# One layer of a graph network: the nodes' destination share made once ahead of the loop, and a bias row that ScalarE copies

## The chip, the core and the metric

The kernel runs on one core of one Trainium2 chip. The core has TensorE (PE in the rows), VectorE (DVE), ScalarE (ACT), GpSimd (POOL) and SyncE (SP), which here only issues transfers; 16 DMA engines carry the transfers of all queues. The metric is the device time of one execution in microseconds, the median of three runs.

## The reference

`x` has 12,500 nodes of 64 numbers; there are 200,000 edges, sorted by destination, each with a source, a destination, 64 attributes and a distance. `ssp` is softplus minus ln 2.

```
nodes    = x[edges].reshape(E, 128)               # source's row, destination's row
gates    = (ssp(edge_attr @ We1 + be1) @ We2 + be2) * (1 - sigmoid(5 * (dist - 3.5)))
h        = ssp(nodes @ Wn1 + bn1) @ Wn2 + bn2     # Wn1 is 128x128, Wn2 is 128x64
messages = h * gates
sums     = zeros_like(x).at[dst].add(messages)
out      = layernorm(x + x + ssp(sums @ Ws1 + bs1) @ Ws2 + bs2)
```

The upper half of `Wn1` meets the source's row and the lower half the destination's. The kernel calls `x[dst] @ Wn1[64:]` the destination share.

## The kernel before

**Tiling.** The edges are cut into 391 quads of 512 (`NQ`). A quad has two halves of 256 edges, and since edges are sorted, the destinations of a half lie in a window of 64 nodes (`W`). Everything is float32 except the bias matmul.

**One quad.** GpSimd gathers the 512 source rows by four indirect transfers of 128 rows (L392) into `ga`, a ring of 16 quads. SyncE loads the edge attributes (`ea`), a table of the edges' places in their windows (`relb`) and the two windows of `x` (`xw`, four quads in the ring, 16 KB per window). TensorE turns `ea` and `ga` (L492, L494) into `ps_xe`, ScalarE copies that to `xe` (L729). TensorE turns the windows (L482), VectorE copies them (`xwT`, L944), TensorE multiplies them with the lower half of `Wn1` (L506), VectorE copies the result (`bw`, L952). `front` (L526, L512) makes the first layers: source rows by `Wn1`'s upper half, plus `bw` by the one-hot matrix `ohT` that VectorE makes from `relb` (`pick`, L935), and the edges' layer. ScalarE makes |z|, exp and ln (L737 to L752), VectorE adds them up (`hidden`, L965, L969). `mid` (L537, L539, L543) makes the second layers in one bank of 512 columns: L537 lays the bias rows down with a bfloat16 matmul whose stationary side is ones (three terms of the bias in three rows of `biasb`), the others add to it. VectorE multiplies by gate and cutoff (`message`, L976, L984). `back` (L555) sums messages by window with the one-hot `oh`, and `flush` (L1002) adds the sums to `acc`, which holds all nodes.

**The order.** It is written out by hand. In step s TensorE does front(s), the transposes of s+1, the window's transpose of s+3 and its share of s+2, back(s-3), mid(s-1). Every engine walks through the same steps and waits on counters. GpSimd's gather for quad q waits only until the transposes of quad q-16 are done (`xe_t`, at least q-15). Node work (the last formula) rides along from step 206 on: each group of 500 nodes takes eight steps; the last groups come behind the last quads. `general_step` is another branch, which these inputs do not take.

**The prologue.** SyncE loads the index rows; `src_rows` and `rel_rows` tell TensorE to turn them (L434), ScalarE copies them to `srcT`, `relT`, `cutT` (L672, L713, L718, L722). VectorE also zeroes `acc` (L887) and prepares biases (L891 to L911). `x` for the node work comes last by five transfers (L319), behind the first four quads' loads. The queue of SyncE is served in order.

## Time and profile before

| what | us |
|---|---|
| median of three runs (lowest, highest) | 2017.89 (2017.35, 2018.57) |
| the profiled execution's own time | 2017.24 |
| its span, first to last instruction | 2015.2 |
| TensorE busy (matmul) | 1867.2, 93% |
| GpSimd busy | 1485.7, 74% |
| VectorE busy | 1457.8, 72% |
| ScalarE busy | 1314.3, 65% |
| the chain that ended last | PE 64%, POOL 18%, issue 9% |

The page's busy tenths show all engines at an even height from the third slice to the last. The share of an engine is an average: what limits the kernel has to be read by stage, from the waits, and from whether an engine that is not busy was waiting for anything. The granted TensorE clock was 0.982 of full over the execution.

### The profile page before, as it was taken

How to read it: one execution, taken by the hardware profiler on the slowest of the kernel's cores; microseconds unless marked ns; L12 is line 12 of the kernel's file. 1: busy time of each engine (PE TensorE's matmuls, PEld its weight loads, DVE VectorE, ACT ScalarE, POOL GpSimd, SP SyncE). 2: the span in 40 equal slices, each digit the busy share in tenths (PEclk: the TensorE clock that was granted, in tenths of full speed). 3: DMA queues.
4: the chain of work that ended last, by engine and by line, in shares of the span. 5: the costliest groups of instructions: out<-in, count | busy, mean ns of one | idle time of the engine just before them, and what ended most of it. 6: DMA issues, size and time to landing. Idle time of an engine off the chain costs nothing.

```text
span 2015.2 us, 59246 instructions
## 1 busy us (share of the span) xinstructions
PE 1867.2 (93%) x17363; PEld 1452.6 (72%) x17559; DVE 1457.8 (72%) x4245; ACT 1314.3 (65%) x2929; POOL 1485.7 (74%) x1572
## 2 busy tenths in 40 slices
PE   2699999999999998999899999999999999999997
PEld 2577777777777776776677777777777777777775
DVE  6488888888877666766667677677767776777776
ACT  2466666666666666666667676766666666767675
POOL 6777777777777777777777777777777777777770
PEclk9899999999999999999999999999999999999998
DMA  5333333332333222322223233233333332333330
GB/s 123 93 72 69 72 67 71 67 71 66 73 66 67 66 69 62 70 67 65 66 65 72 64 74 66 67 73 68 71 68 72 69 70 65 69 72 71 69 70 22
DMA packets 252737, 139.95 MB, mean 69 GB/s; under 512 B 94796, under 2 KB 226393, under 8 KB 252588
## 3 DMA queue, kind: packets, MB, share of 16 engines
q1 hardware_dynamic: 198874, 85.72, 15.4%
q0 software_dynamic: 50048, 51.35, 14.7%
q8 instruction: 119, 1.95, 0.4%
q10 hardware_dynamic: 3666, 0.68, 0.2%
q14 instruction: 30, 0.25, 0.0%
HBM read 134.12 MB, written 3.47 MB: 68 GB/s over the span
## 4 chain that ended last, share of the span: by engine, by line
PE 64%; POOL 18%; issue 9%; ACT 2%; SPq 2%; DVE 2%; DMA 1%; ACTq 1%; DVEq 1%; POOLq 0%
POOL ga L392 18%; PE ps L526 15%; PE ps L539 12%; PE ps L543 7%; PE ps L512 5%; PE ps L506 5%; PE ps L492 5%; PE ps L555 5%; PE ps L494 3%; PE ps L564 2%; PE ps L537 2%; PE ps L482 1%; SPq L319 1%; PE ps L573 1%; DMA ga<-in_x_dram,srcT 1%
## 5 line engine op out<-in xcount | busy, mean ns | idle before, releaser
L392 POOL DMA_INDIRECT ga<-in_x_dram,srcT x1564 | 1484.7, 949 | 481.0 <-issue 469.2
L737 ACT ACTIVATE lg<-ps,bn1c 128x512 f32<-128x512 f32 x391 | 268.6, 687 | 619.5 <-PE ps L512 577.4
L539 PEld LDWEIGHTS ps<-wn,hid 128*128 128x128 f32 x3128 | 416.6, 194 | 10.2
L539 PE MATMUL ps<-wn,hid 128*128 128x64 f32 x3128 | 392.9, 269 | 31.2 <-issue 29.5
L965 DVE SCALAR_TENSOR_TENSOR hid<-ps,neg_b,lg 128x512 f32<-128x512 f32 x391 | 293.3, 750 | 49.2 <-ACT lg L752 25.5
L526 PE MATMUL ps<-xe,wn 64*128 64x256 f32 x1564 | 276.8, 431 | 24.6 <-DVE hid L969 15.3
L944 DVE COPY xwT<-ps 64x128 f32<-64x128 f32 x391 | 110.0, 281 | 253.9 <-PE ps L555 215.5
L1002 DVE TENSOR_TENSOR acc<-acc,ps 64x64 f32 x782 | 171.6, 219 | 143.2 <-issue 134.2
L543 PE MATMUL ps<-we,hid 128*128 128x128 f32 x1564 | 260.8, 289 | 0.0
L729 ACT COPY xe<-ps 128x512 f32<-128x512 f32 x391 | 229.5, 587 | 45.2 <-PE ps L494 44.5
L746 ACT ACTIVATE lg<-lg 128x512 f32<-128x512 f32 x391 | 253.7, 649 | 0.0
L750 ACT ACTIVATE lg<-lg 128x512 f32<-128x512 f32 x391 | 248.0, 634 | 0.0
L526 PE MATMUL ps<-ohT,bw 64*128 64x256 f32 x1564 | 236.0, 378 | 0.0
L492 PE MATMUL ps<-ident,ea 128*128 128x128 f32 x782 | 172.8, 303 | 42.9 <-DMA ga<-in_x_dram,srcT 29.0
L543 PEld LDWEIGHTS ps<-we,hid 128*128 128x128 f32 x1564 | 207.2, 193 | 0.0
L506 PE MATMUL ps<-wn,xwT 64*128 64x128 f32 x782 | 191.3, 325 | 4.1 <-DVE xwT L944 4.1
L935 DVE TENSOR_SCALAR ohT<-relb,iota_p 128x256 f32<-128x256 uint8 x391 | 144.6, 370 | 62.3 <-PE ps L512 60.4
L969 DVE SCALAR_TENSOR_TENSOR hid<-ps,neg_b,lg 128x256 f32<-128x256 f32 x391 | 185.7, 475 | 0.0
L739 ACT ACTIVATE lg<-ps,be1c 128x256 f32<-128x256 f32 x391 | 182.5, 467 | 0.0
L984 DVE TENSOR_TENSOR msg<-ps,gcut 128x256 f32<-128x256 f32 x391 | 165.9, 424 | 19.7
L555 PE MATMUL ps<-oh,msg 128*64 128x64 f32 x3128 | 177.5, 235 | 2.5 <-DVE acc L1002 2.5
L512 PE MATMUL ps<-xe,we 64*64 64x128 f32 x3128 | 179.3, 299 | 0.0
(120 smaller groups left out, 2301.5 us busy)
## 6 DMA issues: line engine op xcount, KB each, us to landing
ea<-in_edge_attr_dram SPq DMA_DIRECT2D x195, 256.0 KB
ga<-in_x_dram,srcT POOLq DMA_INDIRECT x1564
relb<-rel_tab SPq DMA_DIRECT2D x196, 64.0 KB
xw<-in_x_dram SPq DMA_DIRECT2D x782, 16.0 KB
xs<-in_x_dram SPq DMA_DIRECT2D x5, 625.0 KB
out_dram<-xs SPq DMA_DIRECT2D x25, 125.0 KB
rows_i<-in_dst_dram SPq DMA_DIRECT2D x1, 768.0 KB
rows_d<-in_edge_weight_dram SPq DMA_DIRECT2D x1, 768.0 KB
```

Of the source, the lines that this page charges most:

```text
L392: pool.indirect_dma_start(to[:, t % 2, t // 2, :], None, x, bass.IndirectOffsetOnAxis(ap=idx[:, t:t + 1], axis=0)).then_inc(done, 16)
L492: pe.transpose(ps_xe[:, k * P:(k + 1) * P], ea[:, u, k, :], ident[:, :])
L506: pe.matmul(ps_b, xwT[:, u % 2, :], wn1[0:D, 1, :], start=True, stop=True).then_inc(b_mm, 1)
L512: mm = pe.matmul(ps[k * D:(k + 1) * D, 2 * (u % 2) + j, PAIR:PAIR + P], we1[half, :], xe[half, slot, 0, k * P:(k + 1) * P], start=True, st ...
L526: pe.matmul(ps[:, 2 * (u % 2) + k, 0:PAIR], weights, rows, start=(end == 0), stop=(end == 1), skip_group_check=True)
L539: pe.matmul(hg[:, t * D:(t + 1) * D], hid[:, u % 2, t * P:(t + 1) * P], wn2[:, :], start=False, stop=False, skip_group_check=True)
L543: mm = pe.matmul(gates[:, :, j, :], hid[:, u % 2, QUAD + j * P:QUAD + (j + 1) * P], we2[:, :].rearrange("p (k d) -> p k d", k=2), start=Fa ...
L555: mm = pe.matmul(ps_s[k * D:(k + 1) * D, 0:W], msg[:, u % 2, 2 * k + j, :], oh[:, u, 2 * k + j, :], start=(j == 0), stop=(j == 1))
L737: act.activation(lg[:, u % 2, 0:QUAD].rearrange("p (k e) -> p k e", k=2), z[:, :, 0:PAIR], ACT.Abs, bias=bn1c[:, 0:1]).then_inc(n_abs, 1)
L746: act.activation(ln_n, ln_n, ACT.Exp, scale=-1.0).then_inc(n_exp, 1)
L750: act.activation(ln_n, ln_n, ACT.Ln, bias=1.0)
L965: dve.scalar_tensor_tensor(out=hid[:, u % 2, 0:QUAD].rearrange("p (k e) -> p k e", k=2), in0=ps[:, 2 * (u % 2):2 * (u % 2) + 2, 0:PAIR], s ...
```

## The change

- A table `b_tab` in memory gets all nodes' destination shares (12,500 x 128 floats) in the prologue: 25 groups of 500 nodes. For a group, TensorE turns `x` (two transposes), VectorE copies (`xT`), TensorE multiplies (four matmuls), ScalarE and VectorE copy half each (`share`, four groups in the ring), SyncE stores 125 rows of 2 KB.
- `x` is therefore loaded first of the large inputs, with a semaphore for each of its five transfers.
- In the loop, `bw` is loaded from `b_tab`, two windows of 64 rows by 512 bytes per quad (four transfers of 32 KB per pair), into a ring of eight. The windows' transposes, their matmuls and VectorE's two copies go.
- The bias matmul goes. ScalarE copies the row `bsum` into the bank (`fill`) behind its logarithms; two matmuls in the prologue open the banks for adding.
- `acc` is zeroed in three parts in the first three steps.
- `back` waits for one one-hot more.

```diff
+        b_tab = nc.dram_tensor("b_tab", (N, F), F32, kind="Internal").ap()
+        share = sb("share", [P, SHARES, 4, F])
-        xw = sb("xw", [P, RING, D])
-        bw = sb("bw", [P, RING, F])
+        bw = sb("bw", [P, BRING, F])
...
+            def load_bw(q, v, firsts):
+                if reached(q, BRING):
+                    sp.wait_ge(z_mm, q - (BRING - 2))
+                for n, first in enumerate(firsts):
+                    sp.dma_start(bw[n % 2 * W:(n % 2 + 1) * W, v + n // 2, :],
+                                 b_tab[bass.ds(first, W), :]).then_inc(s_bw[v], 16)
...
+            for n in range(NS):
+                load_x(n)
             for q in range(0, RING, 2):
                 load_ea(q, q)
...
+            for g in range(NG):
+                sp.wait_ge(sh_act, g + 1)
+                sp.wait_ge(sh_dve, g + 1)
+                sp.dma_start(b_tab[g * GN:(g + 1) * GN, :].rearrange("(p b) f -> p (b f)", b=4),
+                             share[0:PB, g % SHARES, :, :].rearrange("p b f -> p (b f)")).then_inc(sh_st[g % SHARES], 16)
+            for k in range(SHARES):
+                sp.wait_ge(sh_st[k], 16 * len(range(k, NG, SHARES)))
             sp.wait_ge(w_loaded, 16)
...
+            turn(0)
+            for g in range(NG):
+                if g + 1 < NG:
+                    turn(g + 1)
+                shares(g)
+            for g in range(2, RG):
                 transpose_rows(1, g, 1 + g)
...
-            def mid(q, u, hg, ring):
+            def mid(q, u, hg):
                 pe.wait_ge(hid_b, q + 1)
-                if reached(q, ring):
-                    pe.wait_ge(msg_b, q - (ring - 1))
-                pe.matmul(hg, ones_b[:, :], biasb[:, :], start=True, stop=False, skip_group_check=True)
+                pe.wait_ge(filled, q + 1)
...
-                if not known or s + 3 < NQ:
-                    window_turned((u + 3) % RING)
-                if not known or s + 2 < NQ:
-                    window_share(s + 2, (u + 2) % RING)
...
+            for g in range(NG):
+                act.wait_ge(sh_mm, g + 1)
+                if g >= SHARES:
+                    act.wait_ge(sh_st[g % SHARES], 16 * (g // SHARES))
+                act.copy(share[0:PB, g % SHARES, 0:4:2, :], ...).then_inc(sh_act, 1)
+            for g in range(2, RG):
+                tv, pv = evacuate_rows(relT, g, 1 + g)
...
+            def fill(q, hg, ring):
+                if reached(q, ring):
+                    act.wait_ge(msg_b, q - (ring - 1))
+                act.copy(hg, bsum[:, :, :, :].rearrange("p h k d -> p (h k d)")).then_inc(filled, 1)
...
             dve.tensor_copy(rows_f[0][0:RL, RG - 1, :], rows_i[0:RL, 0, RG - 1, :]).then_inc(src_rows, 1)
-            dve.memset(acc[:, :], 0.0).then_inc(acc_zeroed, 1)
+            turned(0)
+            for g in range(NG):
+                if g + 1 < NG:
+                    turned(g + 1)
+                dve.wait_ge(sh_mm, g + 1)
+                if g >= SHARES:
+                    dve.wait_ge(sh_st[g % SHARES], 16 * (g // SHARES))
+                dve.tensor_copy(share[0:PB, g % SHARES, 1:4:2, :], ...).then_inc(sh_dve, 1)
```

SyncE's queue at the start, before (`rows_d` are the distances, the second `rows_i` after them the rest of the sources; `flag_i` is the branch):

```order
L275 DMA rows_i<-in_dst_dram 128x3x512
L262 DMA rows_i<-in_dst_dram 6x512 [waits rows_filled]
L264 DMA rows_i<-in_dst_dram 1x256
L266 DMA rows_i<-in_dst_dram 1x4x64
L290 DMA ea<-in_edge_attr_dram 128x4x128 x2
L310 DMA rows_d<-in_edge_weight_dram 128x3x512
...
L312 DMA rows_i<-in_src_dram 128x2x512
...
L253 TENSOR_LOAD flag_i [waits flag_ready,rel_stored,w_loaded]
```

and after:

```order
L280 DMA rows_i<-in_dst_dram 128x3x512
L267 DMA rows_i<-in_dst_dram 6x512 [waits rows_filled]
L269 DMA rows_i<-in_dst_dram 1x256
L271 DMA rows_i<-in_dst_dram 1x4x64
L317 DMA xs<-in_x_dram 125x5x256 x5
L295 DMA ea<-in_edge_attr_dram 128x4x128 x2
L324 DMA rows_d<-in_edge_weight_dram 128x3x512
...
L326 DMA rows_i<-in_src_dram 128x2x512
...
L332 DMA b_tab<-share 125x512 [waits sh_dve,sh_act] x25
L258 TENSOR_LOAD flag_i [waits w_loaded,sh_st3,rel_stored,sh_st2,flag_ready,sh_st1,sh_st0]
```

The five loads of `x` moved ahead of the attributes, distances and the rest of the sources; 25 stores and the wait for them stand before the branch.

VectorE between those sources and the loop, before (L885 converts the rest of the sources, `ld_src1` is their arrival):

```order
L882 TENSOR_SCALAR flag_i<-flagf 1x1 [waits dve_chain]
L885 CAST rows_i<-rows_i 128x1024 [waits ld_src1]
L886 CAST rows_i<-rows_i 7x512
L887 MEMSET acc 128x12544
L891 TENSOR_SCALAR neg_b<-bn1c 128x1 [waits ld_w]
```

and after:

```order
L909 TENSOR_SCALAR flag_i<-flagf 1x1 [waits dve_chain]
L912 CAST rows_i<-rows_i 128x1024 [waits ld_src1]
L913 CAST rows_i<-rows_i 7x512
L919 COPY xT<-ps 128x250 [waits t_mm] x2
L928 COPY share<-ps 125x2x128 [waits sh_mm]
L919 COPY xT<-ps 128x250 [waits sh_mm,t_mm]
L928 COPY share<-ps 125x2x128 [waits sh_mm]
```

The share's copies stand behind the wait for the sources' arrival; the pattern goes on through 25 groups, and the bias preparation follows them.

TensorE in one step of the loop, before:

```order
L526 MATMUL ps<-xe,wn 128x256 [waits oht_b,b_e,hid_b,xe_e]
L526 MATMUL ps<-xe,wn 128x256
L526 MATMUL ps<-ohT,bw 128x256 x2
L512 MATMUL ps<-xe,we 64x128 x4
L492 MATMUL ps<-ident,ea 128x128 [waits s_ea0,flushed,s_ga9,b_e,xe_e,w_e,s_xw3]
L492 MATMUL ps<-ident,ea 128x128
L494 MATMUL ps<-ident,ga 128x128 x2
L482 MATMUL ps<-ident,xw 64x128
L506 MATMUL ps<-wn,xwT 128x128 [waits b_e,w_e]
L555 MATMUL ps<-oh,msg 64x64 [waits flushed,msg_b,oh_b]
L555 MATMUL ps<-oh,msg 64x64 x3
L537 MATMUL ps<-biasb,ones_b 128x512 [waits msg_b,hid_b]
```

and after:

```order
L549 MATMUL ps<-xe,wn 128x256
L549 MATMUL ps<-ohT,bw 128x256 x2
L534 MATMUL ps<-xe,we 64x128 x4
L524 MATMUL ps<-ident,ea 128x128 [waits xe_e,s_ga7,s_ea2]
L524 MATMUL ps<-ident,ea 128x128
L526 MATMUL ps<-ident,ga 128x128 x2
L577 MATMUL ps<-oh,msg 64x64 [waits flushed,msg_b,oh_b]
L577 MATMUL ps<-oh,msg 64x64 x3
L560 MATMUL ps<-wn,hid 128x64 [waits filled,hid_b]
L560 MATMUL ps<-wn,hid 128x64 x3
```

L482, L506 and L537 are gone, and front waits for a transfer (`s_bw`) where it waited for VectorE's copy (`b_e`).

## Rows read from the trace of the kernel before

**Rows 1.** Page, costliest groups: line, engine, out<-in, count; busy, mean ns; idle before

```profile
L392 POOL DMA_INDIRECT ga<-in_x_dram,srcT x1564 | 1484.7, 949 | 481.0 <-issue 469.2
...
L729 ACT COPY xe<-ps 128x512 f32<-128x512 f32 x391 | 229.5, 587 | 45.2 <-PE ps L494 44.5
```

**Rows 2.** Waits of POOL: line waited for: us in total, times, longest

```profile
POOL ga L392 <- issue: 469.2, 1540, 0.3
```

**Rows 3.** Busy time by stretch: PE, PEld, DVE, ACT, POOL, clock, DMA share, GB/s

```profile
300.00:400.00 100.00, 98.41 (x950) 76.24 (x961) 80.95 (x232) 68.94 (x152) 75.66 (x80) 1.00 0.31 70
600.00:800.00 200.00, 184.40 (x1773) 142.72 (x1792) 139.37 (x408) 131.13 (x285) 151.25 (x161) 1.00 0.29 66
```

**Rows 4.** Timeline of POOL: gather 68 (quad 17), and the last: start, us

```profile
94.67 0.94 POOL L392 DMA_INDIRECT ga<-in_x_dram,srcT  x1 [0.30 <-issue]
...
1966.47 0.94 POOL L392 DMA_INDIRECT ga<-in_x_dram,srcT  x1 [0.30 <-issue]
```

**Rows 5.** Chain of waits: start, us, what; gather to landing, then a step's pieces

```profile
799.84 4.01 DMA ga<-in_x_dram,srcT
...
1119.83 3.24 DMA ga<-in_x_dram,srcT
...
1973.99 0.11 PE ps L482
...
1978.59 0.11 PE ps L482
1978.69 0.42 PE ps L506 x2
...
1979.49 0.32 PE ps L537
```

**Rows 6.** Timeline of the end: last quad's transposes, last store

```profile
1987.01 0.44 PE L492 MATMUL ps<-ident,ea 128*128 128x128 f32 x2
...
2012.27 0.27 SPq L350 DMA_DIRECT2D out_dram<-xs  x1
```

**Rows 7.** Chain of waits: the loads of x on SyncE's queue, and what lands behind

```profile
36.33 0.48 SPq L319
...
52.18 7.53 SPq L319
...
66.46 7.47 DMA xw<-in_x_dram
```

**Rows 8.** Busy time by stretch: input loads, loads of x, last store

```profile
4.00:6.00 2.00, 1.10 (x4) 0.72 (x4) 0.48 (x5) 0.84 (x1) 0.00 (x0) 1.00 1.06 377
...
46.00:48.00 2.00, 0.00 (x0) 0.00 (x0) 0.00 (x0) 0.00 (x0) 1.70 (x2) 1.00 0.46 130
...
2013.50:2014.00 0.50, 0.00 (x0) 0.00 (x0) 0.00 (x0) 0.00 (x0) 0.00 (x0) 0.50 0.32 98
```

**Rows 9.** Page, DMA queues: packets, MB, share of 16 engines

```profile
q0 software_dynamic: 50048, 51.35, 14.7%
```

**Rows 10.** Timeline of the prologue, VectorE, ScalarE and TensorE

```profile
6.80 1.23 DVE L861 CAST rows_i<-rows_i 128x2048 f32<-128x2048 int32 x1 [2.29 <-DMA rows_i<-in_dst_dram]
...
20.77 10.51 DVE L887 MEMSET acc<- 128x12544 f32 x1 [2.56 <-issue]
20.80 0.94 POOL L392 DMA_INDIRECT ga<-in_x_dram,srcT  x1 [0.30 <-issue]
...
23.07 1.13 ACT L713 COPY relT<-ps 128x512 f32<-128x512 f32 x2 [0.29 <-PE ps L434]
...
35.56 0.43 DVE L903 COPY bsum<-brow 128x512 f32<-128x512 f32 x1
...
52.39 0.63 PE L492 MATMUL ps<-ident,ea 128*128 128x128 f32 x2
...
57.25 0.63 PE L494 MATMUL ps<-ident,ga 128*128 128x128 f32 x2
```

**Rows 11.** Busy time behind a wait of TensorE for a gather at 802.4 to 804.1

```profile
804.00:808.00 4.00, 3.91 (x22) 3.13 (x23) 1.01 (x4) 2.24 (x5) 3.09 (x4) 0.54 0.39 95
```

More of the change, by code:

```diff
@@ L436, in transpose_rows, with turn, shares @@
                 mm.then_inc(row_t, 1)
+            def turn(g):
+                pe.wait_ge(ld_x[g // GS], 16)
+                if g >= 2:
+                    pe.wait_ge(t_e, g - 1)
+                for h in range(2):
+                    mm = pe.transpose(ps_t[g % 2][:, h * PB:(h + 1) * PB],
+                                      xs[0:PB, 4 * g + 2 * h:4 * g + 2 * h + 2, :].rearrange("p c d -> p (c d)"),
+                                      ident[0:PB, 0:PB])
+                mm.then_inc(t_mm, 1)
+            def shares(g):
+                pe.wait_ge(t_e, g + 1)
+                if g >= 2:
+                    pe.wait_ge(sh_act, g - 1)
+                    pe.wait_ge(sh_dve, g - 1)
+                for h in range(2):
+                    for c in range(2):
+                        half = slice(c * D, (c + 1) * D)
+                        mm = pe.matmul(ps_sh[g % 2][:, c, h * F:(h + 1) * F], xT[half, g % 2, h, :], wn1[half, 1, :],
+                                       start=True, stop=True)
+                mm.then_inc(sh_mm, 1)
             pe.wait_ge(src_rows, 1)
@@ L462, in _ @@
             pe.wait_ge(ld_bd, 16 * 4)
-            pe.wait_ge(ld_wn, 64)
-            def window_landed(q, u):
-                pe.wait_ge(s_xw[u], per_ring(q, u, RING, 32))
-                if reached(q, 1):
-                    pe.wait_ge(w_e, q)
-                if isinstance(q, int) and 1 <= q < 3:
-                    pe.wait_ge(b_e, q)
-                elif reached(q, 2):
-                    pe.wait_ge(b_e, q - 1)
-                if reached(q, 7):
-                    pe.wait_ge(flushed, q - 6)
-                elif q >= 5:
-                    pe.wait_ge(oh_b, q - 4)
-            def window_turned(u):
-                pe.transpose(ps_w, xw[:, u, :], ident[:, :]).then_inc(w_t, 1)
+            for hg in ps_hg:
+                mm = pe.matmul(hg, ident[:, :], bsum[:, :, :, :].rearrange("p h k d -> p (h k d)"), start=True, stop=True)
+            mm.then_inc(hg_set, 1)
+            pe.wait_ge(sh_act, NG)
+            pe.wait_ge(sh_dve, NG)
             def transposes(q, v):
@@ L496, in transposes @@
                 mm.then_inc(xe_t, 1)
-            def window_share(q, u):
-                pe.wait_ge(w_e, q + 1)
-                if reached(q, 1):
-                    pe.wait_ge(b_e, q)
-                if isinstance(q, int) and q == NQ - 1:
-                    pe.wait_ge(flushed, q - 5)
-                pe.matmul(ps_b, xwT[:, u % 2, :], wn1[0:D, 1, :], start=True, stop=True).then_inc(b_mm, 1)
             def gates_in(u, slot):
@@ L514, in gates_in, with front @@
                 return mm
-            def front(q, u, node=None):
+            def front(q, v, node=None):
+                u, b = v % RING, v % BRING
                 pe.wait_ge(xe_e, q + 1)
@@ L524, in front @@
                         half = slice(k * D, (k + 1) * D)
-                        weights, rows = (wn1[half, 0, :], xe[half, u % 2, 1, :]) if end == 0 else (bw[half, u, :], ohT[half, u % 2, :])
+                        weights, rows = (wn1[half, 0, :], xe[half, u % 2, 1, :]) if end == 0 else (bw[half, b, :], ohT[half, u % 2, :])
                         pe.matmul(ps[:, 2 * (u % 2) + k, 0:PAIR], weights, rows,
@@ L548, in back @@
             def back(q, u):
-                pe.wait_ge(oh_b, q + 1)
+                pe.wait_ge(oh_b, q + 1 if isinstance(q, int) and q == NQ - 1 else q + 2)
                 pe.wait_ge(msg_b, q + 1)
@@ L629, in general_step @@
                 gates_in(u, 0).then_inc(z_mm, 1)
-                mid(q, u, ps_hg[0], 1)
+                mid(q, u, ps_hg[0])
                 with pe.Fori(0, SB // 2) as b:
@@ L1114, in _ @@
             with dve.If(general):
+                dve.memset(acc[:, :], 0.0).then_inc(acc_zeroed, 1)
+                dve.wait_ge(acc_zeroed, 1)
                 dve.memset(flagf[0:1, 1:2], 0.0).then_inc(g_src, 1)
@@ L1136, in _ @@
                 for s in range(RING):
+                    if s == 3:
+                        dve.wait_ge(acc_zeroed, 3)
                     fast_step(s, s)
-                dve.wait_ge(ld_x, 16 * NS)
+                    if s < 3:
+                        dve.memset(acc[:, s * ACC3:min((s + 1) * ACC3, SB * P)], 0.0).then_inc(acc_zeroed, 1)
                 with dve.Fori(1, NG + 1) as k:
```

125 lines of the change are left out of this document (46 added, 79 removed).

## Prediction

> **What bounds the kernel now.** I read the groups of instructions by line first. TensorE is busy 93% of the span, and one could stop there. But the line to look at is GpSimd's: 1564 gathers of 949 ns, and 481 us of idle time that is nearly all "issue" [rows 1]. The waits of GpSimd say it outright: before 1540 of 1564 gathers it waited for nothing, at most 0.3 us each [rows 2]. Busy and idle together are 1966 us: GpSimd issues gathers back to back from start to end, one every (1966.47 - 94.67) / (1563 - 68) = 1.252 us [rows 4], 5.01 us per quad. Only 16 quads of buffer stand between it and TensorE, and it was never held up by them.
>
> The stages then show TensorE catching up with it. TensorE's step takes 1978.59 - 1973.99 = 4.60 us without node work [rows 5], less than 5.01, so in 300 to 400 it is busy 98% (still behind, having started late) and in 600 to 800 only 92%, waiting for gathers [rows 3]. With node work it falls behind again: the last gather starts at 1966.5 and its data are there 3.2 to 4.0 us later [rows 5], say 1970.1, but TensorE turns them at 1987.0 [rows 4, 6]. So the end is made of GpSimd's 1966.5 us, a backlog of 16.9 us, and a tail of 2015.2 - 1987.0 = 28.2 us. Everything that takes work off TensorE can win the backlog and no more. What moves the end one to one is whatever stops GpSimd.
>
> **What the change takes out of the loop.** Per step 0.11 (L482), 0.42 (L506) and 0.32 us (L537) of TensorE's chain [rows 5], 0.85 us of 4.60, leaving 3.75 us. Over 391 steps that is 332 us of TensorE and, above 5.01 us per quad, worth nothing. Node work no longer makes it late, so the backlog goes: -16.9 us. The tail has one bias matmul less on its path, -0.3. VectorE loses two copies. ScalarE gets one copy of 512 columns per step; L729 has that size and takes 587 ns [rows 1], and its 1314.3 us busy (page) over 391 steps, 3.4 us, plus 0.6 make 4.0, below 5.01. It stands behind the logarithms, where VectorE's `hidden` (two instructions) has to run anyway before `mid`, so it hides in the tail too; without that cover it costs 0.6 once. Window loads double to 64 KB per quad, at a DMA share of 0.3, and are asked for about four steps ahead: nothing. Waiting one-hot earlier in `back`: VectorE makes it a step before, nothing. Without the prologue the span would be 1970.1 + 28.2 - 0.3 = 1998.0.
>
> **What the change puts into the prologue.** GpSimd starts quad 17 at 94.67 [rows 4], so its 16 quads of buffer are full four gathers earlier, at 89.7. Quad 17 needs the transposes of quad 1, which stand behind `front(0)`, and that needs the table's last store. Call the end of these transposes T; GpSimd then stands still for S = T - 94.7, and the end moves by S. In the kernel before T was 57.25 + 0.63 = 57.9 [rows 10].
>
> Step 1, the loads of `x`. They took from 36.33 to the landing of what was queued behind them, 66.46 + 7.47 = 73.93: 37.6 us, 7.5 us per 640 KB once the queue is full [rows 7], or 85 GB/s. The DMA share was then 0.46, of which the gathers' 14.7% [rows 9] leave 0.31, that is 5 of 16 engines [rows 8]. The last store of the output, also 125 rows, shows 0.32 [rows 8]. Distances, attributes and sources in 128 rows show 1.06 and 377 GB/s. The Trainium skill has the reason ("DMA: Bandwidth & Descriptors", on why a DMA increments its semaphore by 16): a transfer uses the largest number of engines up to 16 that divides the slowest dimension, 5 for 125 rows; it makes the same of the new stores, which no row shows; by it and by the output's row alike they get 5 engines, and if they had 16 this case would turn (first rival).
>
> In the new order `x` goes right behind the destinations, which landed by 6.80 [rows 10]. It ends at about 44, and on these five engines the attributes, distances and the rest of the sources wait behind it: 1.8 MB at 377 GB/s with the gathers' share is 5.6 us, and some 2 us for weights. The sources arrive at 52. VectorE waits for them before its first `xT` copy, so the whole table starts at 52, although `x` was there in parts. First store's data at 57 (two conversions, a copy, a round of matmuls, the share's copy and an issue, 0.4 to 1.2 us each; estimate).
>
> Step 2, the stores. 25 x 256 KB on five engines. One engine moves 377 / (1.06 x 16) = 22.2 GB/s in 2 KB rows read, and 98 / (0.32 x 16) = 19.1 GB/s in 1 KB rows stored [rows 8]. The new rows are 2 KB, so I take 22.2: 2.3 us per store, 2.7 while gathers take 14.7%. Bounds: 2.2 and 3.2. The engines' part of a group (about 2 us of matmuls, less on the others) is shorter, so stores set the pace. Gathers stop at 89.7: 12.1 stores by then, and 8.9 more until the twenty-first has landed, 8.9 x 2.3 = 20.5: 110.2. That frees the ring's place for the last group, whose copies end at 111.
>
> Step 3, what stands behind the last group on ScalarE and TensorE. The index rows from `relT`'s third group on, and the bias preparation, took from 23.07 to 35.99 [rows 10], 12.9 us. Two bank-opening matmuls of 512 columns: 1.9. First transposes to second transposes' end: 57.88 - 52.39 = 5.5. Together 20.3. The other path is four stores more (9.2), the relb and table loads of the first pair (five issues at 0.5 to 0.65, landing 2) and 3.7 us of front(0) and its followers: about 20. They tie; I take 21. T = 132, S = 37.3.
>
> `acc`'s zeroing of 10.51 us [rows 10] is now three pieces of 3.5 us in VectorE's first steps, with `hidden` queued behind each and TensorE's `front` two steps later behind that. Steps 1 to 4 so take about 5 to 6 us where GpSimd allows 5.01: 1 us, bounds 0 and 3. The Trainium skill ("SBUF — State Buffer", on who interferes with whom) says that a VectorE instruction in a two-port mode keeps GpSimd from writing descriptors; by it these 10.5 us would stop the gathers too. The trace disagrees for this instruction: beside the 10.51 us memset the gather took 0.94 us as always [rows 10].
>
> The clock. Behind a wait of 1.7 us at 802 to 804 TensorE's granted clock was 0.54 for 4 us [rows 11], that is mostly 1.2 GHz of 2.4. With 3.75 of 5.01 us busy such spells will be more frequent. They can't last beyond use: a slow step takes up to 7.5 us, TensorE is then busy throughout, and the 16 quads of buffer keep GpSimd going. But one such spell may hang over the tail: +1 (0 to 5).
>
> **Sum.** 1998.0 + 37.3 + 1 + 1 = 2037.3 us of span against 2015.2, +22.1. The profiled execution took 2017.24, 2.0 above its span, and the median of the runs is 0.65 above that: 2017.9 + 22.1 = **2040.0**.
>
> **Rivals.** (1) The stores are spread over 16 engines, or overlap so well that only the engines' 2 us per group count: T falls to 52 + 25 x 2 less what overlaps, about 100, S = 6, time 2009. For it: nothing shown; against: the output's stores of the same 125 rows. Faster.
> (2) The mechanism holds but is cheaper: sources at 46, stores at 2.2 and 2.5, and step 3 at 17. Then the last group ends at 102, T = 119, S = 24, 2026; with both paths of step 3 running beside the stores, T = 114 and 2021, no change. For it: PE and ScalarE could hide part of the rows' turning under slow stores, which the written order forbids but for one group.
> (3) The clock: TensorE swings so often that its average step is above 5.01 us in the node stage. A tenth of 375 quads at 7.5 us without catching up would be 38 x 2.5 = 94 us. Against it: it catches up 1.26 us at each fast step. With part of it left at the end, and stores at 3.2 us, 2055.
> (4) The memset stops gathers after all: +10.5, 2050.
> (5) TensorE is the bound and 332 us go: 1686. The gathers' waits exclude it [rows 2].
> Moving VectorE's wait would change little: `x` and the table together occupy five engines from 6 to about 119 without a real gap.
>
> **Chances.** Forecast 0.70, (1) 0.07, (2) 0.10 of which half within the bound, (3) 0.08, (4) 0.04, (5) 0.01. The upper end of the costs (sources at 56, stores 2.7 and 3.2) gives S = 50, 2053; the lower end 2026; reaching into the rivals, 2019 to 2055. What this kernel's measurement can tell is 0.2%, 4 us: faster 0.09, same 0.07, slower 0.84.
>
> **What would show it.** In the profile after: gathers begin at 6.5, stop near 90 after 64 or 68 of them, go on near 132, and from there are back to back at 1.252 us; their idle time names TensorE once with some 37 us. VectorE's first `xT` copy is near 52 behind the sources. 25 stores 2.2 to 3.2 us apart, DMA share near 0.45. TensorE is busy near 78% and its waits name the gathers in nearly every step; the last transposes come 3 to 4 us behind the last gather, and the tail is 27 to 33 us. The prediction is wrong if the stores come faster than 2 us apart, if the table is done before 100, if gathers stretch beyond 1.26 us in the loop, or if TensorE waits for `bw` in it.

## The result: slower, and the profile after

| | before | after |
|---|---|---|
| time, median (lowest to highest), us | 2017.83 (2015.78 to 2018.93) | 2036.12 (2032.88 to 2040.36) |
| span of the profiled execution, us | 2015.2 | 2032.2 |
| GpSimd's last gather starts, us | 1966.5 [rows 4] | 2000.5 |
| last quad's transposes start, us | 1987.0 [rows 6] | 2003.0 |
| TensorE busy; VectorE; ScalarE; GpSimd | 93%; 72%; 65%; 74% | 85%; 65%; 75%; 73% |

The ratio is 1.0095, with a 95% interval of 1.0083 to 1.0107. The change takes 139.5 us of busy time off TensorE (1867.2 to 1727.7) and makes the kernel 18 us slower. All of that can be read from GpSimd. First the groups of the page of after (line, engine, out<-in, count; busy, mean ns; idle before and its releaser):

```profile
L406 POOL DMA_INDIRECT ga<-in_x_dram,srcT x1564 | 1485.1, 950 | 514.6 <-issue 474.2
L524 PE MATMUL ps<-ident,ea 128*128 128x128 f32 x782 | 166.0, 294 | 221.5 <-issue 205.7
L779 ACT COPY ps<-bsum 128x512 f32<-128x512 f32 x391 | 231.8, 593 | 0.4 <-DVE msg L1002 0.4
```

The gathers cost what they cost before [rows 1], but GpSimd's idle time has grown by 33.6 us (481.0 to 514.6). TensorE now stands idle ahead of its first transposes of a quad (L524), 221.5 us in all. The new copy takes 593 ns, as L729 of before did (587 ns). The waits of GpSimd in after say what stopped it (waited for: us in total, times, longest):

```profile
POOL ga L406 <- PE ps L526: 35.5, 7, 32.3
```

Of the 35.5 us one wait alone is 32.3. The timeline of GpSimd in after shows where it stands, how little follows, and the last gather (start, us, what, idle before):

```profile
121.17 0.94 POOL L406 DMA_INDIRECT ga<-in_x_dram,srcT  x1 [32.25 <-PE ps L526]
142.55 0.94 POOL L406 DMA_INDIRECT ga<-in_x_dram,srcT  x1 [1.71 <-PE ps L526]
...
2000.47 0.95 POOL L406 DMA_INDIRECT ga<-in_x_dram,srcT  x1 [0.30 <-issue]
```

GpSimd stops at 88.9, with its 16 quads of buffer full, and waits for the transposes of quad 0 (L526). From 142 on it never stops again, so its last gather starts 34.0 us later than before. What follows that gather has become 17.0 us shorter: 2032.2 - 2000.5 = 31.7 us against 2015.2 - 1966.5 = 48.7. 34.0 - 17.0 = 17.0 us is the whole difference of the spans. The chain of waits of after tells what the 32 us are made of (start, us, what):

```profile
42.79 6.60 DMA rows_i<-in_src_dram
...
49.41 0.69 DVE rows_i L912
...
95.03 7.39 DMA b_tab<-share
...
102.51 0.37 ACT share L731
...
115.24 3.65 PE ps L511 x4
118.89 1.37 issue
120.27 0.41 PE ps L524 x2
...
125.24 3.21 DVE acc L1152
...
131.13 3.54 DVE acc L1152
```

The sources land at 49.4, the store that frees the ring's place for the last group lands at 102.4, the last group's copies end at 102.9, and the first transposes start 17.4 us later, behind the index rows, the bias rows and the two matmuls that open the banks (L511, four rows of the trace). The last two rows are the pieces of `acc`'s zeroing, now on the path. Stretches of after (busy of PE, PEld, DVE, ACT, POOL; clock, DMA share, GB/s):

```profile
40.00:50.00 10.00, 0.00 (x0) 0.00 (x0) 0.59 (x1) 0.00 (x0) 7.56 (x9) 1.00 0.64 193
...
100.00:110.00 10.00, 7.01 (x36) 5.60 (x35) 1.36 (x6) 6.34 (x9) 0.00 (x0) 1.00 0.31 121
...
1000.00:1900.00 900.00, 782.38 (x7442) 596.35 (x7441) 586.94 (x1597) 713.97 (x1582) 680.88 (x720) 0.99 0.32 75
...
2013.00:2032.00 19.00, 8.41 (x44) 7.31 (x44) 8.38 (x29) 3.93 (x12) 0.00 (x0) 0.50 0.04 13
```

With the gathers at rest (100 to 110) the stores alone show a DMA share of 0.31, five of 16 engines, and 121 GB/s. From 1000 to 1900 TensorE is busy 782.38 / 900 = 87% at a clock of 0.99. The last 19 us run at half the clock; the last 19 us of the kernel before show 0.67.

### The profile page after: what moved, and what is told of

Same layout as the page of the kernel before. It is cut to its first block, busy times and chain, and to the rows that moved or that the text cites. A ratio compares the mean times of both kernels' runs of the same rounds, so it can differ in the third digit from the quotient of the medians.

```text
span 2032.2 us, 54125 instructions
## 1 busy us (share of the span) xinstructions
PE 1727.7 (85%) x16249; PEld 1311.9 (65%) x16249; DVE 1313.0 (65%) x3506; ACT 1532.5 (75%) x3345; POOL 1486.0 (73%) x1572
## 4 chain that ended last, share of the span: by engine, by line
POOL 45%; PE 27%; issue 18%; DMA 3%; DVE 2%; SPq 2%; ACT 1%; DVEq 1%; ACTq 0%; POOLq 0%
POOL ga L406 45%; PE ps L549 7%; PE ps L560 7%; PE ps L564 3%; PE ps L524 2%; PE ps L534 2%; PE ps L577 2%; DMA b_tab<-share 2%; PE ps L526 1%; SPq L317 1%; PE ps L586 1%; DVE hid L987 0%; SPq L295 0%; DMA ga<-in_x_dram,srcT 0%; PE ps L595 0%
## 5 line engine op out<-in xcount | busy, mean ns | idle before, releaser
L406 POOL DMA_INDIRECT ga<-in_x_dram,srcT x1564 | 1485.1, 950 | 514.6 <-issue 474.2
L560 PE MATMUL ps<-wn,hid 128*128 128x64 f32 x3128 | 437.9, 284 | 13.5 <-DVE hid L987 10.6
L560 PEld LDWEIGHTS ps<-wn,hid 128*128 128x128 f32 x3128 | 383.5, 193 | 43.1 <-DVE hid L987 15.3
L524 PE MATMUL ps<-ident,ea 128*128 128x128 f32 x782 | 166.0, 294 | 221.5 <-issue 205.7
L549 PE MATMUL ps<-xe,wn 64*128 64x256 f32 x1564 | 286.0, 444 | 1.4 <-ACT xe L750 1.4
L975 DVE TENSOR_TENSOR oh<-ps,relT 128x256 f32<-128x256 f32 x391 | 164.3, 420 | 180.2 <-PE ps L577 175.1
L524 PEld LDWEIGHTS ps<-ident,ea 128*128 128x128 f32 x782 | 79.3, 142 | 303.2 <-issue 282.2
L564 PE MATMUL ps<-we,hid 128*128 128x128 f32 x1564 | 269.0, 296 | 0.0
L549 PE MATMUL ps<-ohT,bw 64*128 64x256 f32 x1564 | 244.2, 390 | 0.0
L779 ACT COPY ps<-bsum 128x512 f32<-128x512 f32 x391 | 231.8, 593 | 0.4 <-DVE msg L1002 0.4
L564 PEld LDWEIGHTS ps<-we,hid 128*128 128x128 f32 x1564 | 214.0, 199 | 0.0
```

The costliest lines, as they stand in the source:

```text
L406: pool.indirect_dma_start(to[:, t % 2, t // 2, :], None, x, bass.IndirectOffsetOnAxis(ap=idx[:, t:t + 1], axis=0)).then_inc(done, 16)
L524: pe.transpose(ps_xe[:, k * P:(k + 1) * P], ea[:, u, k, :], ident[:, :])
L549: pe.matmul(ps[:, 2 * (u % 2) + k, 0:PAIR], weights, rows, start=(end == 0), stop=(end == 1), skip_group_check=True)
L560: pe.matmul(hg[:, t * D:(t + 1) * D], hid[:, u % 2, t * P:(t + 1) * P], wn2[:, :], start=False, stop=False, skip_group_check=True)
L564: mm = pe.matmul(gates[:, :, j, :], hid[:, u % 2, QUAD + j * P:QUAD + (j + 1) * P], we2[:, :].rearrange("p (k d) -> p k d", k=2), start=Fa ...
L779: act.copy(hg, bsum[:, :, :, :].rearrange("p h k d -> p (h k d)")).then_inc(filled, 1)
```

## Experiments

The first question is whether the loss is the prologue and nothing else. The second is which steps of the prologue make it, and the third what the change does to the loop itself. Of each kernel the median is given with its ratio to the kernel before in the same comparison.

**The ScalarE copy without the table.** The kernel before, windows turned in the loop as there, with only the bias matmul replaced, and the bias rows and bank openings that go with it:

```diff
-                pe.matmul(hg, ones_b[:, :], biasb[:, :], start=True, stop=False, skip_group_check=True)
+                pe.wait_ge(filled, q + 1)
...
+                fill(q, ps_hg[u % 2], 2)
```

> The kernel before with one part of the change: ScalarE copies the bias row, the bias matmul goes; windows are turned in the loop as before. Theory (the end is GpSimd's 1966.5 us, then a backlog of TensorE, then a tail): TensorE's step falls by 0.32 us to 4.28 without and 4.8 with node work, below GpSimd's 5.01, so this part alone takes the whole backlog of 16.9 us: span 1998 to 2000, median 2001. Rival A (TensorE's work counts): 391 x 0.32 = 125 us, median 1893. Rival B (ScalarE's added copy of 0.6 us per step is late somewhere): 2018 or more.

Measured: 1998.3 us (1998.04 to 1999.16), ratio 0.9899 [0.9878, 0.992]: faster by 1.0%. The new copy on its page:

```profile
L757 ACT COPY ps<-bsum 128x512 f32<-128x512 f32 x391 | 233.8, 598 | 0.0
```

Its waits, GpSimd's and TensorE's:

```profile
POOL ga L389 <- PE ps L494: 3.4, 11, 0.3
...
PE ps L492 <- DMA ga<-in_x_dram,srcT: 74.0, 89, 2.0
```

And the line of the first transposes of each quad (duration ns min/median/max, first and last start):

```profile
L492 PE MATMUL ps<-ident,ea x782: 272/299/474, 48.7 to 1968.6; 128*128 128x128 f32 x196
```

GpSimd's gathers end at the time of before (1965.8), and the last transposes start at 1968.6 instead of 1987.0 [rows 6]. How much TensorE's step gives for that, a step without node work tells. In the chain of the kernel before (start, us, what):

```profile
155.56 0.41 PE ps L506 x2
...
156.36 0.32 PE ps L537
156.68 0.84 PE ps L539 x8
...
160.16 0.41 PE ps L506 x2
```

and in the chain of this kernel, where L537 is the second layer:

```profile
156.89 0.42 PE ps L506 x2
...
157.68 1.03 PE ps L537 x8
...
161.36 0.41 PE ps L506 x2
```

The step has come down from 4.60 to 4.47 us. The bias matmul's 0.32 us is gone, but the second layer's matmuls behind it take 1.03 us and no longer 0.84. So 0.13 us less per step, and not the 0.32 that was expected, is enough to clear the backlog, and everything more that the table takes off TensorE meets the gathers.

**The table with a ring of 32 quads.** The changed kernel with `ARING = 32`; `share` and the general path's scratch borrow other tiles for their memory, and the loop with node work is written out for steps that 32 doesn't divide. The prologue stays as it is.

> The changed kernel with a gather ring of 32 quads in place of 16 (share lies in the memory of acc, which is zeroed later); prologue as in the changed kernel. Theory (the slow-down is nothing but GpSimd standing still with a full ring from 89 to 121, moved one to one to the end): GpSimd goes on, TensorE starts at 121 with 25 quads waiting and catches up at about 1.1 us per quad; median 2036 less 35 = 2001. Rival (TensorE's late start costs by itself, or the loop is slower by the doubled window bytes or the clock): 2015 to 2036.

Measured: 2000.65 us (1998.92 to 2003.68), ratio 0.9913 [0.989, 0.9936]. The wait of 32.3 us is gone from its waits:

```profile
POOL ga L406 <- PE ps L526: 6.1, 20, 0.3
```

Its line of the first transposes:

```profile
L524 PE MATMUL ps<-ident,ea x782: 272/299/474, 121.6 to 1969.5; 128*128 128x128 f32 x196
```

The first transposes are as late as in the changed kernel (121.6 against 120.3), and yet the time falls by 35 us, because the gathers went on meanwhile (the last one starts at 1966.9, not 2000.5) and TensorE caught up. A late start of TensorE costs nothing by itself. What costs is that GpSimd runs out of buffer, and it costs one to one.

**The bias matmul back in the changed kernel.** The reverse of the first diff, on the changed kernel.

> The changed kernel with the bias matmul back in the loop and without ScalarE's copy: the table part of the change alone. Theory (TensorE at 4.3 and 4.8 us per quad is still faster than GpSimd's 5.01, only the prologue counts): the same as the changed kernel within 3 us, 2033 to 2039. Rival (the copy helps or costs in the loop): more than 5 us away on either side.

Measured: 2041.77 us (2040.36 to 2045.8), ratio 1.0112 [1.0085, 1.014], 5.6 us above the changed kernel. That is outside the expected range, on the side of the rival, though the ratios of the two kernels (1.0095 there) overlap within their intervals. GpSimd's waits for TensorE are 40.5 us in all, 5.0 more (35.3 the longest), and the last transposes start at 2010.0, 2.5 us behind the last gather at 2007.5, as in the changed kernel (2.5). So the matmul in the loop costs nothing there, and what is lost is lost in the prologue and the first steps. The first transposes start at 123.0 instead of 120.3. The three bias rows made behind the table (3.4 us in the chain) replace the two bank openings (3.65), and are not the reason: ahead of the first transposes TensorE stands 4.46 us on "issue" where the changed kernel has 1.37. Why was not followed, nor were the other 2.3 us of stops, nor the 3.5 us by which GpSimd is busy longer (1489.5 against 1486.0).

**The loads of `x` behind the source rows.** Only the order on SyncE's queue changes:

```diff
-            for n in range(NS):
-                load_x(n)
             for q in range(0, RING, 2):
...
             load_tail(src, rows_i[:, 0], ld_src[1])
+            for n in range(NS):
+                load_x(n)
```

> The changed kernel with the five loads of x behind the distances and the rest of the sources, so that VectorE is free at about 17 and not at 50. Theory (five DMA engines carry x and then the 25 stores without a gap, and that sets when the table is done): last store 1 to 5 us earlier, GpSimd still stands still for 27 to 31 us, median 2031 to 2035. Rival (the order of VectorE's wait is the cost, 32 us): GpSimd never stands still, median 2003.

Measured: 2025.8 us (2022.71 to 2026.77), ratio 1.0023 [1.0011, 1.0035]. That is 10 us less, beyond what either theory expected of it. Its chain of waits:

```profile
28.15 6.50 SPq L317
...
34.78 14.86 DMA b_tab<-share
```

And its waits of GpSimd:

```profile
POOL ga L406 <- PE ps L526: 26.6, 7, 22.5
```

The first groups are ready before `x` is in, and their stores queue on the five engines behind it; the first lands at 34.78 + 14.86 = 49.6 and the others follow 2.18 us apart, so the last group comes at 93.3 instead of 102.5. In the changed kernel the engines of `x` have a pause between what is loaded and the first store (issued at 52.6). The stretch from 48 to 53 in the changed kernel, and in this one:

```profile
48.00:53.00 5.00, 2.18 (x14) 1.63 (x16) 2.41 (x6) 0.37 (x1) 3.81 (x4) 1.00 0.15 31
```

```profile
48.00:53.00 5.00, 2.23 (x14) 1.61 (x16) 1.50 (x4) 0.75 (x2) 3.78 (x5) 1.00 0.42 145
```

A DMA share of 0.15 is what the gathers take by themselves (14.7% [rows 9]). The pause, 4 to 5 us, is about half of the 9.2 us by which the last group comes earlier; the rest was not followed.

**The stores in two pieces.** 125 rows are split into 112 and 13, `x` left alone:

```diff
-                sp.dma_start(b_tab[...], share[0:PB, ...]).then_inc(sh_st[g % SHARES], 16)
+                for p0, p1 in ((0, 112), (112, PB)):
+                    sp.dma_start(b_tab[...][p0:p1, :], share[p0:p1, ...]).then_inc(sh_st[g % SHARES], 16)
```

> The changed kernel with only the table's stores cut into 112 and 13 rows; x is loaded as in the changed kernel, so the sources still come near 49. Theory: groups go at 1.76 us from 52 on, the last is copied near 96 instead of 103, first transposes 17.5 us behind it, GpSimd stands still 6 to 7 us less: median 2028 to 2031. Rival (the stores were never the pace): 2036.

Measured: 2025.31 us (2023.88 to 2029.38), ratio 1.0032 [1.0016, 1.0047]. GpSimd's longest wait is 21.6 us (25.0 in all) against 32.3: 11 us gained where 5 to 8 were expected. The groups come 1.76 us apart from the first to the last, whose copy starts at 92.7 where 96 was expected: no copy waits for a store any more.

**Stores and loads in two pieces.** The same split for `load_x` too.

> The changed kernel with each load of x and each store of the table cut into 112 and 13 rows, the same bytes. Theory (125 rows go over 5 engines, 112 over 16): x is there by 20, sources by 25, groups then go at the engines' own pace of 1.76 us, last group at 70, first transposes near 88, GpSimd stands still for 0 to 2 us; median 2001 to 2005, faster than before. Rival (the stores' pace is memory's or the queue's, not the number of engines): 2 us per group stays, GpSimd stands still for 20 us or more, 2025 or more.

Measured: 2008.78 us (2008.23 to 2011.68), ratio 0.9951 [0.9935, 0.9968]. The chain of this kernel:

```profile
20.77 10.27 DMA rows_i<-in_src_dram
```

One stretch of it (columns as above):

```profile
80.00:100.00 20.00, 14.46 (x56) 8.75 (x56) 5.03 (x19) 7.51 (x13) 11.54 (x13) 0.50 0.25 52
```

And its waits of GpSimd:

```profile
POOL ga L408 <- PE ps L528: 14.8, 15, 5.1
```

The sources land at 31.0 (25 was expected) and from there the groups come 1.76 us apart, at the pace of TensorE, VectorE and ScalarE. 14.8 us of stops are left where 0 to 2 were expected: 5.1 before the first transposes, which start at 93.2 and not near 88, and 6.4 in three stops between 114 and 131. TensorE works at half its clock from 80 to 100, and the three zeroing pieces (3.17, 3.54 and 3.55 us in the chain) still stand in the first steps. The time missed the expectation by 4 to 7 us; how much of the stops the late sources, the clock and the zeroing each make was not tried apart.

**The zeroing of `acc` ahead of the sources.** VectorE writes the whole tile once, before it waits for the source rows, and not in its first steps:

```diff
+            dve.memset(acc[:, :], 0.0).then_inc(acc_zeroed, 1)
             dve.wait_ge(ld_src[1], 16 * 4)
...
                 for s in range(RING):
-                    if s == 3:
-                        dve.wait_ge(acc_zeroed, 3)
                     fast_step(s, s)
-                    if s < 3:
-                        dve.memset(acc[:, s * ACC3:min((s + 1) * ACC3, SB * P)], 0.0).then_inc(acc_zeroed, 1)
```

> The changed kernel with acc zeroed in one piece while VectorE waits for the sources (17 to 49 us), and not in three pieces in the first three steps. Theory: GpSimd's first stop of 32 us stays, the small later ones (3 us in all) go: 2 to 3 us faster than the changed kernel, 2033 to 2034. Rival (a memset of VectorE blocks GpSimd's descriptors): gathers between 17 and 49 us longer than 0.95 us, no gain or a loss.

Measured: 2033.3 us (2031.05 to 2036.96), ratio 1.0066 [1.0042, 1.0091], 2.8 us less than the changed kernel, but the ranges of the two overlap, and the last gather starts at 2000.4 as there (2000.5). Beyond the first stop (32.8 us here, 32.3 there) GpSimd waits 2.4 us instead of 3.2. So in these traces the pieces cost GpSimd under 1 us, and the rest of the 2.8 us is left open.

**All four together.** `x` behind the sources, both splits, the early zeroing.

> The changed kernel with x behind the sources, x and stores cut into 112 and 13 rows, acc zeroed early. Theory: x there by about 32, groups at 1.76 us from 20 on, last group at 64 to 68, first transposes at 82 to 86, before the gather ring is full at 89: GpSimd never stands still, the end is its 1967 us and the tail: median 1998 to 2002, the same as with ScalarE's fill alone (1998). Rival (a cost of the loop itself that the fill alone does not have: doubled window bytes, lower clock): 2005 or more.

Measured: 2014.25 us (2012.43 to 2015.56), ratio 0.9971 [0.9957, 0.9984]: over 12 us above the expectation. GpSimd waits for TensorE never more than 0.3 us. It is slow in another way. Its timeline beside VectorE's:

```profile
18.09 13.68 POOL L408 DMA_INDIRECT ga<-in_x_dram,srcT  x1 [0.30 <-issue]
...
19.90 10.51 DVE L913 MEMSET acc<- 128x12544 f32 x1 [2.56 <-issue]
...
30.34 0.62 DVE L915 CAST rows_i<-rows_i 128x1024 f32<-128x1024 int32 x1
30.89 0.40 DVE L916 CAST rows_i<-rows_i 7x512 f32<-7x512 int32 x1
...
32.08 0.94 POOL L408 DMA_INDIRECT ga<-in_x_dram,srcT  x1 [0.30 <-issue]
```

One gather takes 13.68 us instead of 0.94, and ends behind the zeroing and the casts. In the kernel with the early zeroing alone this did not happen; the same rows there:

```profile
19.72 10.51 DVE L911 MEMSET acc<- 128x12544 f32 x1 [2.56 <-issue]
...
20.40 0.95 POOL L406 DMA_INDIRECT ga<-in_x_dram,srcT  x1 [0.30 <-issue]
```

Nor did it happen in the kernel before [rows 10]. Two more kernels take the suspects apart.

**The zeroing in 25 pieces, in the table's loop.** Against the kernel with all four:

```diff
-            dve.memset(acc[:, :], 0.0).then_inc(acc_zeroed, 1)
...
+                dve.memset(acc[:, g * SB * P // NG:(g + 1) * SB * P // NG], 0.0).then_inc(acc_zeroed, 1)
```

> This is e7_best with one difference: acc is zeroed in 25 pieces of about 502 columns, one behind each group's copy in VectorE's table loop, where VectorE stood still 0.74 us and 0.17 us in each group of 1.76 us. A piece should take 10.51 us / 25 = 0.42 us. In e7_best one gather of GpSimd took 13.68 us where others take 0.94 us, and VectorE's memset of 10.51 us ran from 19.9 to 30.4 inside it. Theory M (that long memset is needed for the long gather): no gather beyond the first takes over 1.1 us, GpSimd never stands still for TensorE by more than 1 us, and the time is 2014.25 - 12.7 = 2001.5, with the sources no longer behind the memset perhaps less: 1998 to 2003. Theory Q (the x loads on 16 engines behind the source rows fill the queues, and the gather waits for that alone): a gather of 10 us or more stays at the same place, and the time is 2010 to 2015.

**The one zeroing, with `x` on five engines again.**

> This is e7_best with one difference: the x loads are in one piece of 125 rows again (five engines), behind the source rows; the stores are still split (112 and 13 rows), and the one memset of 10.51 us still stands ahead of the wait for the sources. Five x loads of 5.2 us or more each land by about 50, faster than five groups of 1.76 us need them, so the table should end at about 75 as in e7_best. Theory both (the long gather needs the memset and x on 16 engines together; e6_memset_early had the memset beside x loads on five engines and only gathers of 0.94 us): no long gather, 2014.25 - 12.7 = 2001.5, range 1998 to 2004. Theory memset alone, or order (the memset stretches a gather whenever the loads stand in this order): a gather of 10 us or more stays, 2011 to 2016.

Measured: with 25 pieces 2004.01 us (2001.69 to 2004.71), ratio 0.9918 [0.9905, 0.9932], 1 us above the expected range, and no gather longer than those that every kernel has; with `x` on five engines 2012.52 us (2011.66 to 2013.41), ratio 0.9964 [0.995, 0.9977], and the long gather again. The timeline of the kernel with `x` on five engines:

```profile
18.24 13.69 POOL L407 DMA_INDIRECT ga<-in_x_dram,srcT  x1 [0.30 <-issue]
...
20.06 10.51 DVE L912 MEMSET acc<- 128x12544 f32 x1 [2.56 <-issue]
...
31.04 0.40 DVE L915 CAST rows_i<-rows_i 7x512 f32<-7x512 int32 x1
```

So `x` on 16 engines is not needed for it. The long zeroing is, and so is the order of the loads: the theory "memset alone, or order" is the one that held, and of its halves the order, since the early zeroing alone did nothing. (The kernel with the early zeroing alone also has its stores in one piece, but the first store is issued at 33.6 here, when the long gather has ended.) Its reason is taken up in the last section.

What the long gather costs is less than its 12.7 us, because GpSimd would have had to stop anyway. With all four its first transposes start at 91.1, and with `x` on five engines at 97.8, both behind the 88.9 at which the buffer is full without a long gather. By the changed kernel's rows, where the gather went on 0.9 us behind the start of the transposes, that would have been a stop of about 3 and about 9.5 us (an estimate). It fits the difference between the kernel with all four and that with 25 pieces, whose first transposes start at 87.6: the last gather starts at 1980.8 against 1971.0, 9.8 us apart. In the kernel with `x` on five engines the time could not have told the theories apart, since 2001.5 was out of reach; the row of the gather does.

The best kernel of this group still stands 5.7 us above the ScalarE copy alone, with gathers of 947 ns in the median where that kernel has 944, and a busy GpSimd of 1490.0 us against 1485.0.

**The loop without GpSimd's bound.** Both kernels with three of the four gathers per quad; a quarter of the source rows of every quad is left zero, and the waits count three gathers.

> The kernel before with three of the four gathers of each quad (the fourth quarter of the source rows stays zero), so that GpSimd needs 3.75 us per quad and is no longer the bound; all else as before. Theory: TensorE sets the pace from end to end, 4.60 us per quad and 5.14 with node work: front(206) at 1018, last transposes near 1963, median 1990 to 1996, 25 us faster than before. Rival (GpSimd was not the bound): 2018.

> The changed kernel with three of the four gathers of each quad, as the kernel before it in this call. Theory: TensorE's shorter step now counts, 3.95 us per quad and about 4.5 with node work, from a start at 125: median 1790 to 1810, some 190 us (10%) faster than its counterpart. Rival (the shorter step is not real, ScalarE or VectorE is next late at about 4.6 us): 1950 or more.

Measured: 1993.53 us for the kernel before (1986.35 and 2000.71), 1792.27 us for the changed one (1792.1 and 1792.44), ratios to the kernel before 0.9869 [0.9777, 0.9961] and 0.8873 [0.884, 0.8905]. Both are as expected. The line of the first transposes with the matmuls of before:

```profile
L492 PE MATMUL ps<-ident,ea x782: 272/327/475, 53.0 to 1970.8; 128*128 128x128 f32 x196
```

The waits of GpSimd in the changed kernel with three gathers, and the same line there:

```profile
POOL ga L406 <- PE ps L526: 331.3, 372, 56.2
```

```profile
L524 PE MATMUL ps<-ident,ea x782: 272/327/473, 124.3 to 1761.4; 128*128 128x128 f32 x196
```

Now GpSimd waits for TensorE in 372 places, so TensorE is the bound in both. It makes 390 steps in 1970.8 - 53.0 = 1917.8 us with the matmuls of before, 4.92 us each, and in 1761.4 - 124.3 = 1637.1 us with those of after, 4.20 us each. The change does save 0.72 us per step, 281 us in all; the rows of the kernel before are those of its longer run, and by the shorter one, 14 us less, it would be 0.68. With four gathers per quad a step can't be shorter than 5.01 us, and none of it is seen.

## Why the prediction was right, point by point

**The bound.** That GpSimd issues back to back and the 332 us taken off TensorE are worth only the backlog was right: the backlog and tail came out 17.0 us shorter, against 16.9 + 0.3 - 1 = 16.2. The kernel with the ScalarE copy alone shows the same gain without the loss, the ring of 32 shows it with the table, and the two kernels with three gathers show that the saving exists. Its size was 0.72 us per step and not 0.85. A step without node work takes 3.95 us in the chain of after (the second layers at 146.73 and 150.68), and not 3.75: the forecast took the bias matmul's 0.32 us off whole, and the matmuls behind it have become 0.19 longer. TensorE, expected at 78%, is busy 85% of the span and 87% of the stage with node work.

**The stop of GpSimd.** Forecast 37.3 us, measured 32.25, plus 1.7 at 142.55 where the forecast had 1 for the zeroing. Its terms:

- The sources: 52 forecast, 49.4 measured (-2.6).
- From the sources to the first store: 5 forecast, 3.2 measured (49.4 to 52.6; -1.8).
- From the first store to the landing of the twenty-first: 53.2 forecast, 49.8 measured (52.6 to 102.4; -3.4), and the last group's copies behind it 0.5 instead of 0.8 (-0.3). Stores 2.7 and 2.3 us apart were forecast. Measured by ScalarE's copies into `share`, the first seven groups come 1.76 us apart, at the computing engines' pace, the next twelve 2.29 (62.65 to 90.17), while the gathers run, and the last four 2.0. The term was sized by 22.2 GB/s per engine from a row of loads [rows 8]; stores of these 2 KB rows ran at 121 / 5 = 24.2. Five engines was right, and so was the slowing by the gathers (2.29 / 2.0 is 14%, where 14.7% was taken).
- From the last group's copies to quad 0's second transposes' end: 15.5 forecast (21 less 5.5 from quad 0 to quad 1), 120.91 - 102.88 = 18.0 measured (+2.5). The two matmuls that open the banks took 3.65 us and not 1.9, and 1.37 us of issue follow. The other path, which was to tie with this one, did not bind: SyncE had issued the first pair's window loads by 115.4.

Together 8.1 less and 2.5 more give -5.6 at quad 0's transposes, where the forecast had 126.5 and the trace has 120.9. In the span the forecast is 5.1 us too high (2037.3 against 2032.2). The median of the runs lies 3.9 us above that span, where 2.7 had been assumed, and so the time misses by 3.9 only (2040.0 against 2036.1). That some terms cancel others is luck; each of them by itself is within 4 us. The profile also names quad 16's gather as the one that waits (for quad 0's transposes), where the prediction followed quad 17's. Both come to the same stop, since quad 17's gathers are due 5.01 us later and quad 1's transposes were forecast 5.5 us behind quad 0's.

**What was hidden.** The ScalarE copy, the doubled window loads and the earlier wait cost nothing in the loop, as said: no wait of TensorE for `bw` is among its waits, and the clock is 0.99 from 1000 to 1900. From 400 to 600 it is 0.95 and from 600 to 1000 it is 0.96, and the gathers went on all the same. The tail's clock was worth about the 1 us given to it: 29.2 us from the last transposes to the end, against 28.2 before. Rival 3 (the clock in the node stage) is refuted by that: from 142 on GpSimd never stopped. Rival 2, the same mechanism at a lower price, had the sign of the miss right (earlier sources, faster stores), but its stop of 24 us is further from the 32.25 than the forecast's.

**What was wrong.** "Moving VectorE's wait would change little: `x` and the table together occupy five engines from 6 to about 119 without a real gap" is refuted. The wait itself was not moved, but making the table's start independent of the sources, by their order on the queue, gave 10 us. There is a gap: from 48 to 53 only the gathers keep the DMA engines busy (a share of 0.15), and it makes about half of the gain. Rival 1 (stores on 16 engines) named the right lever: splitting the stores alone gave 11 us, and splitting both gave a kernel faster than before, at 2008.8. That this is the rival's 2009 is a coincidence, since the rival had only the stores on 16 engines, and that experiment gave 2025.3. Of the signs named in advance, one speaks against the prediction by its letter: the stores were not to come faster than 2 us apart, and the first seven groups come 1.76 apart, before the first copy has to wait for a store. TensorE's transposes also wait on "issue" 227 times and name the gathers only 19 times, where nearly every step was expected to name them.

**Rival 4**, the zeroing that stops gathers, did not show in the changed kernel. In two of the experiments a gather was stretched by 12.7 us (13.68 - 0.94) around the long zeroing. One pair of rows beside each other [rows 10] had looked like proof that this can't happen; it shows only that the zeroing alone doesn't do it.

## What to carry to other kernels

Find the engine that never waits, and ask of a change two things: does it take work from that engine, and does it ever make it run out of buffer. Work that is made once in a prologue costs as much as the bound engine's buffers don't cover of its length; here the cheap half of the change alone (1998.3 us) beats both kernels, and a deeper ring or a shorter prologue turns the whole change from 18 us lost to 9 to 17 us won. For transfers, look at how many engines a shape reaches: 125 rows on five engines against 112 + 13 was worth 11 us on the stores alone.

## What the hardware showed that was not expected

**A gather stretched by VectorE.** Every kernel has one long gather at the same place, of 2.97 us (2.04 in the kernel with 32 quads). In the changed kernel it stands beside VectorE's subtraction of two tiles in SBUF and the casts after it:

```profile
13.18 2.28 DVE L900 TENSOR_TENSOR rows_i<-rows_i,dmin 128x2048 f32<-128x2048 f32 x1
15.50 1.30 DVE L904 CAST rel_u<-rows_i 128x1024 uint8<-128x1024 f32 x2
...
13.34 2.97 POOL L406 DMA_INDIRECT ga<-in_x_dram,srcT  x1 [0.30 <-issue]
```

In the kernel with 25 zeroing pieces a gather beside the casts of the sources took 1.28 us:

```profile
16.67 1.28 POOL L408 DMA_INDIRECT ga<-in_x_dram,srcT  x1 [0.30 <-issue]
...
17.15 0.67 DVE L914 CAST rows_i<-rows_i 128x1024 f32<-128x1024 int32 x1
```

The zeroing itself stretches none: eight gathers of 0.94 to 0.95 us fit beside it in the kernel that only moved it. In the two kernels with the gather of 13.7 us, it begins 1.8 us ahead of the zeroing, so the zeroing can't have stopped it at its start, and ends 0.5 us behind the casts (30.89 + 0.40 = 31.29, 31.77; 31.04 + 0.40 = 31.44, 31.93). What these two have, and the others lack, is casts whose sources had already landed (with 25 pieces they ran at 17.15 without a wait) queued behind the long zeroing. That the casts hold GpSimd up from when they are queued, for as long as the zeroing ahead of them runs, fits all of these rows. It is argued and not shown: no kernel here changed the casts alone.

The Trainium skill ("SBUF — State Buffer", on who interferes with whom) names copies and casts in two-port modes as instructions that block GpSimd, and excludes an instruction with at most one SBUF input outside those modes. An instruction with two inputs in SBUF contends, by the same section, only with a GpSimd instruction that reads SBUF, and descriptor writing is inferred there not to be stopped by it. The rows of the casts agree with it (the gathers of 2.97 and 1.28 us end 0.12 and 0.13 us behind a cast: 15.50 + 0.69 = 16.19, 16.31; 17.15 + 0.67 = 17.82, 17.95), and so do those of the zeroing. For the subtraction the rows don't decide. The long gather begins 0.16 us behind its start and is still out when it ends, at 15.46. But in the kernel with 32 quads the gather before the long one ran beside the subtraction's first 0.78 us (12.85 to 13.63) and took 0.94, and there too the long one ends 0.12 us behind the first cast. So it may be the cast queued behind the subtraction that holds GpSimd up, as above. The prediction had applied the rule for two-port modes to the zeroing, an instruction that the section does not count among them, and should have asked which instructions stand behind it.

**Stores and clock.** Five engines stored 2 KB rows at 24.2 GB/s each, where the 1 KB rows of the output gave 19.1 [rows 8]. TensorE's granted clock was 0.50 from 80 to 100 in the kernel with both splits, and 0.50 over the last 19 us of the changed kernel where it was busy 8.41 us of them; in the loop it stayed between 0.95 and 1.00 although TensorE stood idle before its transposes in more than half of the steps (246 of 391, at most 2.1 us each).
